# Graph attention layer: the high and low halves of the value tables accumulated into one group of 65 PSUM columns instead of two

### What does this kernel compute?

```python
h = jnp.maximum(_layernorm(x, axis=-1), 0.0)          # x: (8, 2048, 256)
h = jnp.einsum('bnd,hde->bhne', h, W)                 # 4 heads of 64
e_src = jnp.einsum('bhne,hte->bhtn', h, a_src)
e_dst = jnp.einsum('bhne,hte->bhtn', h, a_dst)
for t in range(n_types):                              # adj holds 0 or 1 here
    mask = (node_adj == t + 1)[:, None]
    weight = weight + mask * (e_src[:, :, t, :, None] + e_dst[:, :, t, None, :])
weight = leaky_relu(weight, 0.01)
weight = where(node_adj[:, None] == 0, -1e9, weight)
attention = softmax(weight, axis=-1)                  # (8, 4, 2048, 2048)
dst = einsum('bhij,bhje->bhie', attention, h) + bias
out = relu(dst) + h
out = (out - mean) / sqrt(var + 1e-6) * ln_gamma + ln_beta
return x + out                                        # heads side by side
```

### Which lines change?

TensorE now issues two matmuls of 65 columns for each one of 130: first the high half of the table, then the low half, both into the same 65 columns of PSUM, each with its own load of the same mask tile. A pass has 256 such products instead of 128. The first matmul of each tile, which starts the accumulation (`lone`), becomes one of 130 and one of 65 columns instead of one of 260. Since PSUM now holds 130 columns for each tile and not 260, `copy_v` and `evacuate` read half as many columns, and `fold` with its buffer and its semaphore is gone.

```diff
-        lone = [sb(s, f"lone{i}", [1, 2, 2, AUG], F16) for i in (0, 1)]
+        lone = [sb(s, f"lone{i}", [1, 3, AUG], F16) for i in (0, 1)]
...
-        v_part = [sb(s, f"v_part{i}", [P, UNIT_TILES, COLS], F32) for i in (0, 1)]
-        parts = sb(s, "parts", [P, UNIT_TILES, 2, AUG], F32)
+        v_part = [sb(s, f"v_part{i}", [P, UNIT_TILES, AUG], F32) for i in (0, 1)]
...
@@ -945,7 +944,7 @@
 
                     act.wait_ge(half_used, done(halves * p + halves - 1))
                     act.wait_ge(evacuated, freed(p, 2))
-                    nc.scalar.activation(v_part[u % 2][:], m_ps[u % 2][:, :, COLS:2 * COLS], ACT.Copy
+                    nc.scalar.activation(v_part[u % 2][:], m_ps[u % 2][:, :, AUG:2 * AUG], ACT.Copy
                                          ).then_inc(v_copied, 1)
 
                 def square(n):
@@ -1005,17 +1004,24 @@
                     wait_apart(pe, evacuated, freed(p, 2), pe_passed)
                     sums = m_ps[u % 2]
                     for it in range(UNIT_TILES):
-                        nc.tensor.matmul(sums[:, it, 0:2 * COLS], eps_row[:],
-                                         lone[q][:].rearrange("o k l e -> o (k l e)"), start=True, stop=False)
+                        nc.tensor.matmul(sums[:, it, 0:2 * AUG], eps_row[:],
+                                         lone[q][:, 0:2, :].rearrange("o k e -> o (k e)"), start=True,
+                                         stop=False)
+                        nc.tensor.matmul(sums[:, it, AUG:2 * AUG], eps_row[:], lone[q][:, 2, :],
+                                         start=False, stop=False)
                     for m in range(halves):
                         wait_apart(pe, others_done, done(halves * p + m), pe_passed)
                         for it in range(UNIT_TILES):
                             for j in range(half_tiles * m, half_tiles * (m + 1)):
-                                nc.tensor.matmul(sums[:, it, 0:COLS], tile_of(mask[u % 2], j, it),
-                                                 uv[q][:, j, 0:COLS], start=False, stop=False)
-                                last = nc.tensor.matmul(sums[:, it, COLS:2 * COLS], tile_of(other[u % 2], j, it),
-                                                        uv[q][:, j, COLS:2 * COLS], start=False,
-                                                        stop=j == tiles - 1)
+                                for l in (0, 1):
+                                    nc.tensor.matmul(sums[:, it, 0:AUG], tile_of(mask[u % 2], j, it),
+                                                     uv[q][:, j, l * AUG:(l + 1) * AUG], start=False,
+                                                     stop=False)
+                                for l in (0, 1):
+                                    last = nc.tensor.matmul(sums[:, it, AUG:2 * AUG],
+                                                            tile_of(other[u % 2], j, it),
+                                                            uv[q][:, j, COLS + l * AUG:COLS + (l + 1) * AUG],
+                                                            start=False, stop=l == 1 and j == tiles - 1)
                         last.then_inc(half_used, 1)
 
                 with pe.Fori(0, batches) as b:
@@ -1063,28 +1069,21 @@
                     nc.vector.tensor_tensor(any_edge[:], any_edge[:], words, ALU.bitwise_or
                                             ).then_inc(checked, 1)
 
-                def evacuate(p, b, u, h):
+                def evacuate(p, b, u, h, n):
 
                     dve.wait_ge(v_copied, done(p))
-                    dve.wait_ge(folded, done(p - 1))
                     dve.wait_ge(rho_ready, done(b))
+                    if u == 0:
+                        dve.wait_ge(weighted, done(n - 1))
                     for it in range(UNIT_TILES):
-                        sums = m_ps[u % 2][:, it, :]
                         last = nc.vector.scalar_tensor_tensor(
-                            out=parts[:, it, :, :].rearrange("p l e -> p (l e)"), in0=sums[:, 0:COLS],
+                            out=num[:, UNIT_TILES * u + it, :], in0=m_ps[u % 2][:, it, 0:AUG],
                             scalar=rho_now[:, UNIT_TILES * u + it, h:h + 1], in1=v_part[u % 2][:, it, :],
                             op0=ALU.mult, op1=ALU.add)
                     last.then_inc(evacuated, 1)
 
-                def fold(p, n, u):
-                    dve.wait_ge(evacuated, done(p))
-                    if u == 0:
-                        dve.wait_ge(weighted, done(n - 1))
-                    nc.vector.tensor_tensor(num[:, UNIT_TILES * u:UNIT_TILES * (u + 1), :], parts[:, :, 0, :],
-                                            parts[:, :, 1, :], ALU.add).then_inc(folded, 1)
-
                 def invert_sums(n):
-                    dve.wait_ge(folded, done(slots * n + slots - 1))
+                    dve.wait_ge(evacuated, done(slots * n + slots - 1))
                     nc.vector.reciprocal(rden[:], num[:, :, HEAD_DIM]).then_inc(rden_done, 1)
 
                 def weigh(n):
@@ -1171,13 +1170,11 @@
                     if u == 1 and two_before:
                         times_gamma(n - 2, b2, h2)
                     if u >= 2 or before:
-                        evacuate(p - 2, bg, ug, hg)
+                        evacuate(p - 2, bg, ug, hg, n if u >= 2 else n - 1)
                     mask_half(p, n, q, u, 1)
                     if u == 2 and two_before:
                         add_beta(n - 2, h2)
                     other_half(p, u, 0)
-                    if u >= 2 or before:
-                        fold(p - 2, n if u >= 2 else n - 1, ug)
                     other_half(p, u, 1)
                     check_quarter(p, u, h)
                     if u == 0 and two_before:
```

More of the change, by code:

```diff
@@ L800, in edges_block @@
                                               sem(s, "half_used"))
-        checked, evacuated, folded = sem(s, "checked"), sem(s, "evacuated"), sem(s, "folded")
+        checked, evacuated = sem(s, "checked"), sem(s, "evacuated")
         v_copied = sem(s, "v_copied")
@@ L835, in _ @@
                 for one in (neg_ready, rho_ready, bits_done, masks_done, others_done, half_used, checked,
-                            v_copied, evacuated, folded, rden_done, weighted, biased, h_used, summed, centred,
+                            v_copied, evacuated, rden_done, weighted, biased, h_used, summed, centred,
                             squared, var_done, dev_done, rstd_done, scale_done, gamma_done, y_added, y_done):
@@ L866, in load_uv @@
                     sums = hsum_dram[bass.ds(b, 1), :].rearrange("o (l h e) -> o h l e", l=2, h=HEADS)
-                    sp.dma_start(lone[q][:, 1, :, :], sums[:, h, :, :]).then_inc(uv_loaded[q], 16)
+                    sp.dma_start(lone[q][:, 1:3, :], sums[:, h, :, :]).then_inc(uv_loaded[q], 16)
                 def load_x(b):
@@ L1209, in _ @@
                 n = heads - 1
-                evacuate(passes - 2, batches - 1, slots - 2, HEADS - 1)
+                evacuate(passes - 2, batches - 1, slots - 2, HEADS - 1, n)
                 invert_deviation(n - 1)
                 scale(n - 1)
-                fold(passes - 2, n, slots - 2)
                 times_gamma(n - 1, batches - 1, HEADS - 2)
-                evacuate(passes - 1, batches - 1, slots - 1, HEADS - 1)
-                fold(passes - 1, n, slots - 1)
+                evacuate(passes - 1, batches - 1, slots - 1, HEADS - 1, n)
                 invert_sums(n)
```

### What did one profiled run look like?

One profiled execution on the slowest core, in us unless ns is written; L12 is line 12 of the kernel. 1 busy time (PEld: TensorE's weight loads), 2 busy tenths in 40 slices (PEclk: granted clock), 3 DMA queues, 4 the chain that ended last, 5 costly groups with the idle time before them and its releaser, 6 DMA issues. The chain is left out here.

```text
span 1648.8 us, 43766 instructions
## 1 busy us (share of the span) xinstructions
PE 1353.1 (82%) x17840; PEld 1195.2 (72%) x17840; DVE 1502.2 (91%) x2548; ACT 1292.9 (78%) x1201; POOL 164.5 (10%) x118
## 2 busy tenths in 40 slices
PE   5988898239988998889799979887989799889980
PEld 3544455139887888888798879886988788888880
DVE  4888899658998999899989998998999899999994
ACT  3878788389987888788878978886988698888800
POOL 0455455400000000000000000000000000000000
PEclk9999999669999999899999989998999899999995
DMA  6999885981495669565956595668567765834101
GB/s 144 243 291 274 282 282 186 318 263 53 85 161 140 149 139 158 143 148 129 181 147 174 119 173 131 180 107 152 130 180 129 130 162 149 155 120 148 46 2 52
DMA packets 215627, 261.99 MB, mean 159 GB/s; under 512 B 147144, under 2 KB 147536, under 8 KB 204880
## 3 DMA queue, kind: packets, MB, share of 16 engines
q1 hardware_dynamic: 212880, 225.62, 44.9%
q0 software_dynamic: 2560, 33.56, 19.6%
HBM read 253.12 MB, written 106.70 MB: 218 GB/s over the span
## 5 line engine op out<-in xcount | busy, mean ns | idle before, releaser
L1014 PE MATMUL m_ps<-uv,mask 128*128 128x130 f16 x8192 | 1026.2, 226 | 87.5 <-DVE other L1056 86.1
L1016 PE MATMUL m_ps<-uv,other 128*128 128x130 f16 x8192 | 1025.7, 227 | 2.2 <-issue 2.2
L939 ACT ACTIVATE bits<-s_row,neg_now 128x2048 int8<-128x2048 f32 x504 | 973.4, 1995 | 7.9 <-DMA s_row<-score_cols 4.4
L1014 PEld LDWEIGHTS m_ps<-uv,mask 128*128 128x128 fp8e4 x8192 | 830.2, 102 | 120.5 <-issue 120.5
L1016 PEld LDWEIGHTS m_ps<-uv,other 128*128 128x128 fp8e4 x8192 | 824.7, 101 | 1.7 <-issue 1.7
L1050 DVE TENSOR_TENSOR mask<-bits,at 128x1024 int32<-128x1024 int32 x256 | 310.8, 1215 | 15.0 <-PE m_ps L1016 9.3
L1056 DVE TENSOR_TENSOR other<-mask,at 128x1024 int32<-128x1024 int32 x256 | 311.0, 1216 | 0.0
L534 PE MATMUL h_ps<-wx,normed_t 128*128 128x296 f32 x512 | 150.2, 439 | 31.5 <-DVE score L626 31.5
L1008 PE MATMUL m_ps<-lone,eps_row 1*128 1x260 f16 x512 | 80.9, 278 | 115.0 <-DMA lone<-h_sum 50.6
L1073 DVE SCALAR_TENSOR_TENSOR parts<-m_ps,rho_now,v_part 128x130 f32<-128x130 f32 x512 | 144.2, 343 | 33.0 <-ACT v_part L948 33.0
L367 POOL TENSOR_TENSOR tables<-whole,tables 128x1040 f16<-128x1040 f32 x64 | 144.6, 2261 | 145.6 <-ACT tables L492 145.6
(11 more groups left out here) (82 smaller groups left out, 840.9 us busy)
## 6 DMA issues: line engine op xcount, KB each, us to landing
uv_rows<-tables SPq DMA_DIRECT2D x32, 1040.0 KB, 8.6
uv<-uv_rows SPq DMA_DIRECT2D x32, 1040.0 KB
edge_pairs<-adj_dram POOLq DMA_DIRECT2D x32, 1024.0 KB, 13.7
s_row<-score_cols SPq DMA_DIRECT2D x32, 1024.0 KB, 7.3
h_rows<-haug SPq DMA_DIRECT2D x8, 2080.0 KB
h_own<-h_rows SPq DMA_DIRECT2D x8, 2080.0 KB, 18.2
xt<-x_dram SPq DMA_DIRECT2D x8, 2048.0 KB, 9.9
y<-x_dram SPq DMA_DIRECT2D x8, 2048.0 KB, 19.1
```

Source lines behind the costliest of these rows:

```text
L939: one = nc.scalar.activation(of_node(bits[q][:].bitcast(I8), j), s_row[q][:], ACT.Sign, scale=-1.0, bias=neg_now[q][:, j:j + 1])
L1014: nc.tensor.matmul(sums[:, it, 0:COLS], tile_of(mask[u % 2], j, it), uv[q][:, j, 0:COLS], start=False, stop=False)
L1016: last = nc.tensor.matmul(sums[:, it, COLS:2 * COLS], tile_of(other[u % 2], j, it), uv[q][:, j, COLS:2 * COLS], start=False, stop=j == til ...
```

### How fast was the old version?

| | |
|---|---|
| time, median of 3 runs | 1654.58 us (1653.26 to 1656.38) |
| the profiled execution | 1650.53 us, span 1648.8 us |
| VectorE busy | 1502.2 us (91% of the span) |
| TensorE matmul busy | 1353.1 us (82%), 17840 instructions |
| TensorE weight load busy | 1195.2 us (72%), 17840 instructions |
| ScalarE busy | 1292.9 us (78%) |
| matmuls of `mask` and of `other` (L1014, L1016) | 8192 each, mean 226 and 227 ns of one, overlapping |
| mean granted clock of TensorE | 0.924 of full speed |

### Faster or slower?

The edit cost 9.6% of the run time.

The changed kernel took 1813.7 us (median of 4 runs, 1807.73 to 1818.63) against 1653.92 us for the kernel before on the same chip: a ratio of 1.0962, 95% interval 1.0922 to 1.1002, so 160 us slower. The profiled execution took 1818.63 us, its span 1816.8 us.

The account below looks back on a forecast made before the run. TensorE was to become tightest at 8.65 us a pass, VectorE right behind at 8.5; with mutual waits 8.9 instead of 9.2 us, 0.3 x 128 = 40 us less: 1615 us, between 1565 and 1800 us.

Parts of the forecast that it names:

- 0.69 us a pass to gain: VectorE in the second stage: losing the fold saves 0.42 us a pass, four shorter evacuations 0.27 us.
- a reckoned 275: VectorE's evacuation: 65 fewer columns at about 1.04 ns each save 68 ns of 343.
- the 90 us given as its ceiling: Whole kernel: VectorE stops the gain at about 90 us, however fast TensorE's pairs are.
- a pair of load and product would take 31.7 ns: TensorE's 65-column products: 27.1 ns plus 4.6 ns of the pair's own, so 256 take 8.1 us instead of 7.5.
- The break-even of 34 ns: TensorE's pair of load and 65-column product: near 34 ns a pair the change neither gains nor loses.
- the step on which the forecast saw its risk: TensorE's pair time: estimated at 31.7 ns, close to break-even near 34 ns, a miss upwards being far more expensive.
- the strongest way to a slower kernel: TensorE's pairs start no closer than 40 ns: 256 take 10.2 us, a pass 10.8, kernel about 1860 us; slower had 0.42.
- The step that failed: TensorE's pass in the second stage: 8.1 us for 256 products, with opening products and semaphores 8.65 us.
- The pass before was put at 9.2 us: Second stage of the kernel before: 128 passes in about 1180 us make 9.2 us a pass.
- the 8.5 and 8.65 us forecast for the two engines: Second stage after the change: VectorE would need 8.5 us a pass, TensorE 8.65 us.
- The opening products and semaphores were put at 0.55 us: TensorE's share of a pass beside its 256 products, put at 0.55 us, within the 8.65 us.
- the 40 us that were forecast: Whole kernel: 0.3 us a pass x 128 passes, 40 us less; faster by over 0.2% had chance 0.54.

### Why was the prediction wrong?

The main cause of the 160 us: TensorE uses up its instructions almost twice as fast, and the blocks in which they are fetched come too late. A pair of weight load and 65-column product takes 32.4 ns, so a block of 256 instructions lasts 4.2 us instead of 7.5 us. With the kernel's own bulk transfers under way, TensorE stood still for 1.64 us of an 11.39 us pass inside its products (0.04 us of 9.89 before), and each of the 67 pauses over 0.3 us between 600 and 1500 us ended 1.19 to 1.63 us behind the landing of an instruction block. With the tables, score rows and adjacency transfers shrunk to a few bytes in batches 1 to 7, and every instruction kept, the changed kernel took 1615.65 us and the kernel before 1629.86 us: 198 us less for the one, 23 us less for the other.

That VectorE set the pace before and had 0.69 us a pass to gain: right. The evacuation went from 343 to 277 ns against a reckoned 275, and the fold of 0.42 us is gone. With the low halves of the tables left out, so that TensorE was no limit, the kernel took 1584.4 us against 1653.21: a gain of 69 us, under the 90 us given as its ceiling. It would have been larger but for six pauses of VectorE, 40.1 us in all, one each time that its loop over the batches goes back; the kernel before has no such pauses.

That a pair of load and product would take 31.7 ns: nearly right, 32.4 ns measured at full clock, 8.3 us for 256 of them against 8.1. The break-even of 34 ns was not crossed at full clock (with the products at 1.2 GHz counted in, the mean distance was 34.3 ns: 8.79 us for 256), so the step on which the forecast saw its risk was not the one that failed.

That the strongest way to a slower kernel was a floor of 40 ns under such a pair, with 1860 us: the time came near to it (1813.7), but by luck, since no such floor showed.

The step that failed is the one from 256 products to the length of a pass, 8.1 us plus openings and semaphores makes 8.65: it took for granted that TensorE is always supplied with instructions. The page before showed the queue of instructions with 157 packets and 2.57 MB, a share of 0.6%. By its share it looks harmless. It had to be read as a deadline instead: 2.57 MB over 157 packets is 16 KB, a block that lasts 7.5 us and would last 4.2, and 67% of the DMA engines' time was taken by transfers between 600 and 1500 us (58% after the change).

Three smaller terms. The pass before was put at 9.2 us and measures 9.89 us over six batches, so the 8.5 and 8.65 us forecast for the two engines started from too low a base. The opening products and semaphores were put at 0.55 us a pass of TensorE and measured 0.96 us, waits included. And the clock was left out of the sum: the granted clock between 600 and 1500 us was 0.92 after the change and 0.97 without the bulk transfers, and 2257 of the 24,576 products of six batches had the distance of 1.2 GHz (55 ns) against 796. Those 1461 products at 22 ns more are 0.33 us a pass, on top of the 1.64. All 25 stretches at 1.2 GHz in that time begin during a standstill of TensorE of 1.7 to 4.8 us or at most 1.4 us behind its end. Against the kernel before the clock explains little: with its own standstills it was granted 0.94, and 787 products there had 108 ns instead of 58.7, which is 0.4 us a pass against 0.5 after the change.

Without its pauses the change would have gained less than the 40 us that were forecast, too: 14 us between the two kernels without bulk transfers. There the pass takes 9.60 us (9.70 for the kernel before), of which products one behind the other are 8.47, openings and waits 0.86 and remaining pauses 0.28. TensorE is then the limit, busy 96.40 us of 100 between 1000 and 1100 us, and VectorE's gain is mostly spent on waiting for it.

That both kinds of bulk transfer delay a block is shown (1744.09 us with the tables and score rows shrunk and the adjacency transfers kept). The trace also shows where the delay arises. In the 3 us before the packets of the 67 blocks behind the pauses began, other packets took 99% of the time of the 16 DMA engines (46% the casts of the adjacency, 53% the queue of all other bulk transfers); before the other 107 blocks between 600 and 1500 us it was 29% (1% and 28%). The packets themselves took as long in both cases (medians of 949 and 964 ns), so a late block began late. On which DMA engine and behind which packet it stood is open.

VectorE's pauses where its loop goes back, five of 10.1 to 11.6 us and one of 6.8 after the change and six of 1.6 to 2.1 us without the bulk transfers, end 1.5 to 1.8 us behind a packet of 8 KB on the second instruction queue. They look like late instructions too, but no run tests it, and why the kernel before has none is open. They are not the cause of the 160 us: the time around the opening products, where TensorE would have to wait for VectorE, is 0.96 us a pass with the bulk transfers and 0.86 without. A kernel with the same number of wide products and twice the instructions at an unchanged pace could not be built: two empty instructions a product were dropped before they reached the chip (still 157 packets), and two more weight loads stretched the distance of the products from 59 to 98 ns.

### What carries over to other kernels?

Before splitting an instruction into two short ones on an engine that is nearly full, work out how long 16 KB of its instructions will last and compare it with how long such a block may take to come while the kernel's bulk transfers run: with 4.2 us a block this kernel lost 1.64 us a pass, with 6.3 us (wide products with two more weight loads each) 0.2 us, and with 7.5 us almost nothing. When all engines become idler and the kernel slower, look for pauses named "issue" inside a run of equal instructions, count the instructions between them, and hold their ends against the landings on the instruction queue. Cutting the bulk transfers down with all instructions kept, once in each kernel, tells such a wait from a slower engine.

### What did the runs show of the hardware?

- After the change TensorE paused for 0.3 to 4.3 us at multiples of about 127 pairs of load and product, and each pause ended 1.19 to 1.63 us (median 1.38) behind the landing of a 16 KB instruction packet.
- Where its loop goes back, at the start of a batch, TensorE stood for 3.5 to 7.6 us in both kernels and went on 1.95 to 2.16 us behind the landing of such a packet.
- A weight load of 128x128 fp8 fits beside a 65-column product: 32.4 ns a pair on average at full clock, 58.7 ns a pair for 130 columns. The Trainium skill, TensorE: Matmul & The Clock Gate, section Back-to-back issue gap, has N / 2.4 + 2.5 ns between isolated matmuls; an estimate by it is 29.6 and 56.7 ns, and both measurements lie 2 to 3 ns above.
- Weight loads with no product between them stood 40 to 50 ns apart, so two superfluous loads raised the distance of 130-column products from 59 to 98 ns and the kernel from 1652.95 to 2143.64 us.
